# Attention outputs of two key groups packed before the turn, and an output projection of 128 full rows

## The edit

The rescaling writes only the 16 outputs of each head, without the sum and the rows behind it, and places the two key groups side by side in one tile of 32 columns a head pair. That tile is turned back once for each half of the queries, after its second key group, so that all 128 rows hold outputs. The rows of the projection's weights are laid out to match, the zeroed rows and their memset go, and each 128 columns of the projection take one product. The first half's projection now waits for the first half's turn alone.

```diff
-        wo = sb("b_wo", [P, KV, C])
+        wo = sb("b_wo", [P, C])
...
-        o_norm = sb("b_onorm", [P, KV, PX])
+        o_pack = sb("b_opack", [P, 2, HALF // (2 * DK), 2 * DK])
+        o_norm = sb("b_onorm", [P, PX])
...
-            sp.wait_ge(wo_zero, 1)
             wo_rows = dram["L2_attn_Wo"].rearrange("(h e) n -> h e n", e=DK)
             for h in range(HEADS):
-                j = h % GROUP
-                sp.dma_start(wo[32 * j:32 * j + DK, h // GROUP, :], wo_rows[h]).then_inc(wo_loaded, 16)
+                at = 2 * DK * (h % GROUP) + DK * (h // GROUP)
+                sp.dma_start(wo[at:at + DK, :], wo_rows[h]).then_inc(wo_loaded, 16)
...
-            pool.memset(wo[:], 0.0).then_inc(wo_zero, 1)
...
             def out_of(n, g):
-                kv, half = g // 2, g % 2
                 dve.wait_ge(pv_done, STEPS * n + TILES * (g + 1))
-                positive(dve, o_done, 4 * n + g)
+                positive(dve, o_step, 8 * n + 2 * g)
                 nc.vector.transpose(o_flip[:], ps_o[:]).then_inc(o_free, 1)
...
                 dve.wait_ge(o_step, 8 * n + 2 * g + 1)
+                positive(dve, o_done, 2 * (n - 1) + half + 1)
                 nc.vector.tensor_tensor(
-                    block, block, o_scale[:].rearrange("p (b a) -> p b a", a=1)
-                    .broadcast_to([P, HALF // (2 * DK), 2 * DK]), ALU.mult).then_inc(o_step, 1)
-                dve.wait_ge(o_step, 8 * n + 2 * g + 2)
-                nc.vector.transpose(o_norm[:, kv, half * HALF:half * HALF + HALF], o_flip[:]).then_inc(o_done, 1)
+                    o_pack[:, half, :, DK * kv:DK * kv + DK], block[:, :, 0:DK],
+                    o_scale[:].rearrange("p (b a) -> p b a", a=1).broadcast_to([P, HALF // (2 * DK), DK]), ALU.mult
+                ).then_inc(o_step, 1)
+                if kv == KV - 1:
+                    dve.wait_ge(o_step, 8 * n + 2 * g + 2)
+                    nc.vector.transpose(o_norm[:, half * HALF:half * HALF + HALF],
+                                        o_pack[:, half].rearrange("p b r -> p (b r)")).then_inc(o_done, 1)
...
-                    pe.wait_ge(o_done, 4 * n)
+                    pe.wait_ge(o_done, 2 * (n - 1) + half + 1)
                     fill(n, name)
                     for j in range(4):
                         c = half * HALF + j * P
-                        for kv in range(KV):
-                            last = nc.tensor.matmul(
-                                ps_x[:, j * P:(j + 1) * P], o_norm[:, kv, c:c + P], wo[:, kv, :],
-                                start=(kv == 0), stop=(kv == KV - 1))
+                        last = nc.tensor.matmul(ps_x[:, j * P:(j + 1) * P], o_norm[:, c:c + P], wo[:],
+                                                start=True, stop=True)
```

More of the change, by code:

```diff
@@ L671, in attention_stage @@
         passed = sem("b_passed")
-        wo_zero = sem("b_wo_zero")
         stats_done = [sem(f"b_stats_done{k}") for k in range(2)]
```

## The program it belongs to

```python
q = (x @ Wq).reshape(b, s, 8, 16)          # 8 heads of 16
kk = (x @ Wk).reshape(b, s, 2, 16)         # 2 key groups, 4 heads each
v = (x @ Wv).reshape(b, s, 2, 16)
q = q.reshape(b, s, 2, 4, 16)
scores = jnp.einsum('bqkgd,btkd->bkgqt', q, kk) / np.sqrt(16)
attn = jax.nn.softmax(scores, axis=-1)
out = jnp.einsum('bkgqt,btkd->bqkgd', attn, v).reshape(b, s, 128)
t = t + out @ Wo                           # 1024 tokens an image
```

## The kernel as it stood

| | |
|---|---|
| median of 3 runs | 4211.57 us (4209.06 to 4211.8) |
| span of the profiled execution | 4206.3 us |
| TensorE busy | 3331.6 us, 79% |
| VectorE busy | 2957.3 us, 70% |
| ScalarE busy | 2087.9 us, 50% |
| GpSimd busy | 1706.9 us, 41% |
| mean granted TensorE clock | 0.918 |

### Profiler output for the unedited kernel

One profiled execution on the slowest core, in us unless ns is written; L12 is line 12 of the kernel. 1 busy time (PEld: TensorE's weight loads), 2 busy tenths in 40 slices (PEclk: granted clock), 3 DMA queues, 4 the chain that ended last, 5 costly groups with the idle time before them and its releaser, 6 DMA issues. The chain is left out here.

```text
span 4206.3 us, 69039 instructions
## 1 busy us (share of the span) xinstructions
PE 3331.6 (79%) x20397; PEld 1654.1 (39%) x20397; DVE 2957.3 (70%) x6280; ACT 2087.9 (50%) x3690; POOL 1706.9 (41%) x2093
## 2 busy tenths in 40 slices
PE   2479999999999999999955999078887778638883
PEld 0212333333333333333224887045555555425552
DVE  7578888878788887888815666557766677546664
ACT  3326666666666666666644776012222212237772
POOL 2111232333232323333234555246666666437772
PEclk9769999999999999999987999589999999869995
DMA  2011112121101111121003332001111111033336
GB/s 93 19 34 25 27 38 38 38 41 40 38 23 28 40 38 38 40 40 40 12 14 112 104 103 96 13 25 37 38 39 38 37 38 38 25 105 104 103 99 255
DMA packets 122359, 226.27 MB, mean 54 GB/s; under 512 B 36048, under 2 KB 41416, under 8 KB 121880
## 3 DMA queue, kind: packets, MB, share of 16 engines
q1 hardware_dynamic: 82776, 142.33, 13.5%
q0 software_dynamic: 33664, 69.27, 5.2%
q10 hardware_dynamic: 5536, 9.99, 0.6%
HBM read 116.99 MB, written 104.50 MB: 53 GB/s over the span
## 5 line engine op out<-in xcount | busy, mean ns | idle before, releaser
L1224 ACT ACTIVATE b_probs<-b_ps_s 128x512 f32<-128x512 f32 x2048 | 1183.6, 596 | 702.2 <-PE b_ps_s L1268 665.7
L1019 DVE TENSOR_REDUCE b_maxes<-b_ps_m 128x1 f32<-128x1024 f32 x1024 | 1217.2, 1216 | 305.3 <-PE b_ps_m L1256 298.4
L1268 PE MATMUL b_ps_s<-b_qs,b_ks 99*128 99x512 bf16 x2048 | 788.8, 389 | 78.9 <-DMA b_qs<-b_m_parts 35.6
L1256 PE MATMUL b_ps_m<-b_ks,b_qs 96*128 96x512 bf16 x2048 | 637.8, 394 | 66.2 <-DVE b_maxes L1019 47.6
L1280 PE MATMUL b_ps_o<-b_probs,b_vs 128*32 128x512 f32 x4096 | 548.9, 608 | 23.4 <-ACT b_probs L1224 22.8
L1268 PEld LDWEIGHTS b_ps_s<-b_qs,b_ks 99*128 99x128 bf16 x2048 | 198.3, 98 | 875.3 <-ACT b_probs L1224 686.1
L938 POOL DMA_INDIRECT slots_in<-b_xn,b_slot x256 | 251.5, 982 | 393.7 <-ACT b_probs L1224 346.6
L1900 POOL DMA_INDIRECT pair_rows<-e_y_out,e_xin x284 | 283.9, 1000 | 131.6 <-issue 84.7
L2538 POOL DMA_INDIRECT cards_in<-d_cards,d_slot x256 | 252.7, 987 | 180.7 <-DVE d_slot L2816 94.0
L2470 POOL DMA_INDIRECT d_y<-slots_out,d_slot_now x256 | 246.8, 964 | 136.0 <-issue 62.7
L1256 PEld LDWEIGHTS b_ps_m<-b_ks,b_qs 96*128 96x128 bf16 x2048 | 191.7, 100 | 239.7 <-DVE b_maxes L1019 113.7
(11 more groups left out here) (493 smaller groups left out, 6426.8 us busy)
## 6 DMA issues: line engine op xcount, KB each, us to landing
b_qs<-b_q_parts SPq DMA_DIRECT2D x96, 256.0 KB, 8.2
e_xin<-cards_in SPq DMA_DIRECT2D x71, 260.0 KB, 2.8
c_xin<-slots_in SPq DMA_DIRECT2D x71, 256.0 KB, 2.6
slots_out<-c_y_out SPq DMA_DIRECT2D x71, 256.0 KB, 2.0
f_pairs<-pair_rows SPq DMA_DIRECT2D x32, 512.0 KB, 8.1
b_q_parts<-b_qparts SPq DMA_DIRECT2D x16, 768.0 KB, 3.4
a_x<-in_x_dram SPq DMA_DIRECT2D x8, 1024.0 KB, 11.1
out_dram<-f_turned ACTq DMA_DIRECT2D x16, 512.0 KB, 6.6
```

The costliest lines, as they stand in the source:

```text
L1019: nc.vector.tensor_reduce(maxes[:, kv, u:u + 1], ps_m[:, u % 2], AX.X, ALU.max).then_inc(m_free, 1)
L1224: nc.scalar.activation(probs[:, s % PROBS, j * HALF:(j + 1) * HALF], ps_s[:, j % 2], ACT.Exp).then_inc(exp_done, 1)
L1256: last = nc.tensor.matmul(ps_m[:, u % 2, half * HALF:(half + 1) * HALF], qs[0:STACK, buffer, h * PX + qt * P:h * PX + qt * P + P], ks[0:ST ...
L1268: nc.tensor.matmul(ps_s[:, j % 2], ks[0:rows, parity, kv * PX + tt * P:kv * PX + tt * P + P], qs[0:rows, parity, h * PX + half * HALF:h * ...
```

## Timing with the edit

New time over old: 0.9913, so faster.

The changed kernel takes 4174.97 us, median of 4 runs (4172.07 to 4181.88), against 4211.68 us, the median of the kernel before with a fourth run added: a ratio of 0.9913 (95% interval 0.99 to 0.9925), 36.7 us less where 44 were forecast. The profiled execution has a span of 4175.7 us and took 4177.43 us.

A forecast was written before the change was run, and what follows sets the result against it. TensorE was taken to set the pace in the attention stage, with its waits for VectorE's row maxima next. 16 x (2.0 + 0.6) = 42 us plus about 2 for the close: 4211.6 - 44 = 4168 us, 8 in 10 between 4152 and 4186.

The forecast's parts named there:

- TensorE's shorter projection: Attention stage, output projection: one product instead of two per 128 columns takes 2.0 us per image off TensorE's own path.
- shorter waits on VectorE: Attention stage: TensorE's waits for VectorE's row maxima shrink by 0.6 us per image, as rescalings shrink and turns go.
- the close of the last image: End of the last image: a plain chain that loses two short products, about 2 us.
- The sizes of its instructions: VectorE per image: four rescalings shrink from 0.69 to 0.43 us, two of four 0.71 us turns go; 2.5 us.
- its bound of 7 us per image for these waits: Attention stage: TensorE's waits for VectorE's row maxima, 35.3 and 60.8 us in about 14 images of 112 us.
- a transfer that wouldn't move up: Slower case: transfers TensorE awaits once per image (1.4 us) stay put; losing 16 x 0.6 us gives 4221 us; slower 0.02.

## Afterwards

### Why the prediction was right, and where its terms were off

Right in direction and within the range: 4175.0 us where 4168 were forecast with 4152 to 4186. The forecast added 32 us for TensorE's shorter projection, 10 for shorter waits on VectorE and 2 for the close of the last image. The first term held. That the sum came within 7 us is in part luck: the VectorE term was too small for the relief alone and too large beside TensorE's part, the close gave nothing, and a wait that wasn't in the sum took about 15 us back.

**The main cause is TensorE's.** The step was that the halved output projection shortens TensorE's own path by 2.0 us per image. With VectorE's old work put back as instructions whose results nobody reads, so that only the halved projection was left, the kernel took 4177.7 us, 33.1 less than before. The products went from 512 to 256 and from 64.8 to 34.8 us busy, and the start of the second half moved up from 4.63 to 3.74 us behind the first, in every image alike. That step holds for the part alone. With VectorE's relief in place already, it was worth 15.1 us, half of its busy time. With the next image's queries loaded earlier as well it was worth 23.7, of 36.8 that it is then worth without VectorE's relief: the missed load below kept back part of it, and the cause of the rest stays open.

**VectorE's relief was sized from the wrong place.** The sizes of its instructions were right: the rescaling fell from 692 to 425 ns (0.43 estimated), so the half-filled strided form cost no more than the estimate, and half the turns back are gone. The Trainium skill, VectorE: DVE Perf Modes, section on the TRN2 errata, states (N+151)/0.96 ns for an fp32 `tensor_tensor` addition of N elements, found exact at 512 and 2048. For the multiplications here that makes an estimate of 691 ns at 512 and 424 at 256, and the trace agrees with both. But the forecast gave the shorter waits 0.6 us per image, about 10 us, on top of TensorE's. (It took an image for 112 us; in the kernel before they lie 119 us apart, which changes its bound of 7 us per image for these waits by little.) With TensorE's old work put back, as products with zeros, the relief was worth 20.8 us; on top of TensorE's part it was worth 2.7, within the spread of the runs. The waits for VectorE did shrink, from 60.8 and 35.3 us to 36.9 and 18.6 in the stretch from 600 to 2200 us, while another wait grew.

**What the forecast missed is a load that had been just in time.** At step 12 of an image's 32, TensorE starts to use the next image's queries and keys. Before, they came barely ahead: 2.7 us of waits in the whole kernel. The chain that brings them starts at steps 2 to 5 (projection, splitting into parts, two stores, twelve loads), ahead of everything that the change shortens, so it didn't move: the store of the query parts is issued 10.7 us ahead of the first projection half in both kernels, in all images but one. The last two key loads landed 14.8 to 16.4 us behind that half before; after, the wait for them ended 15.3 to 17.3 us behind it. TensorE, left to itself, now ends step 12 about 2.4 us earlier in each image: 0.9 in the stretch of the first half and 1.5 behind the second (13.0 instead of 14.5 us, with the loads out of the way). The wait grew to 38.2 us on the products, and behind it TensorE's granted clock fell, to a mean of 0.76 or less over the next 7 us in ten of 14 images, where the end of step 12 had 1.00 in every image before. With the query loads issued ahead of the keys' store, 4159.6 us were measured, 15.4 less than the change alone, and the clock at step 12 was 1.00 again; the same edit in the kernel before gave 4211.4 against 4210.8, nothing. So the change made this wait, and it took about 15 us of the gain, idle time and clock together; their shares were not measured apart. The forecast did look for a transfer that wouldn't move up, but named the one that TensorE already waited for, the row maxima's (24 waits and 35.6 us before, where it counted one of 1.4 us per image); that one improved, from 35.6 to 11.6 us, because the pause at step 12 gave the maxima's chain through VectorE, GpSimd and DRAM time to get ahead. With the queries loaded earlier, and so without the pause, it returned to 31.6 us.

**The 2 us for the close of the last image didn't come.** The forecast took it for a plain chain of products and sums. VectorE reached the last step of its statistics 6.8 instead of 11.6 us after its last turn of outputs out of PSUM (2135.14 to 2141.92, 2165.60 to 2177.22), but GpSimd, which turns them into scales, was issuing scatters of older work, one each 1.26 us, past that point. GpSimd's timeline of the kernel before:

```profile
2177.32 0.96 POOL L938 DMA_INDIRECT slots_in<-b_xn,b_slot  x1 [0.30 <-issue]
2178.31 0.22 POOL L861 TENSOR_TENSOR b_rstd<-b_mv,b_eps 128x8 f32<-128x8 f32 x1
```

VectorE's last statistics before take 0.64 us from 2177.22 us and end 0.4 us ahead of the last scatter. After, VectorE's timeline has them early:

```profile
2141.92 0.64 DVE L998 BATCH_NORM_AGGREGATE b_mv<-b_stats 128x2 f32<-128x6 f32 x8
```

and GpSimd's gets to them 5 us later:

```profile
2146.59 0.96 POOL L936 DMA_INDIRECT slots_in<-b_xn,b_slot  x1 [0.30 <-issue]
2147.57 0.22 POOL L859 TENSOR_TENSOR b_rstd<-b_mv,b_eps 128x8 f32<-128x8 f32 x1
```

The last score products start 30.5 us earlier than before (2162.90 to 2132.45), GpSimd's scales 30.7, and the whole span is 30.6 us shorter: the close gave nothing that the profile shows. (The profiled execution of after lies 2.5 us above its median; between the medians it is 36.7 us.)

### What to carry to other kernels

Work that is cut from the busiest engine's path is worth its full time only until the next chain that doesn't pass through the cut: look for transfers that land just before they are needed, because a wait of zero in the profile says nothing about its margin. A pause that this brings isn't priced by its idle time alone: here the granted clock fell behind it in most images. Two reliefs of one loop are not to be added before it is known which chain ends behind them; here 21 and 33 us alone made 37 together. And a shorter chain at the end of a stage gains nothing where another engine's queue of older work ends later.

### What was not expected of the hardware

The transfers that TensorE waits for run at about a third of the rate that the same 16 DMA engines reach a moment earlier, with the engines busy all the time. DMA busy share in tenths and GB/s in forty slices of the kernel after, first around the store of the query parts (128 partitions), then around the twelve loads, each of which fills 16 partitions, with a few of GpSimd's scatters among them:

```profile
DMA  0000000599999999800000000000510000000000
GB/s 0 0 0 0 0 0 0 200 428 410 391 410 400 428 419 373 328 0 0 0 0 0 0 0 0 0 0 0 237 55 0 0 0 0 0 0 0 0 0 0
```

```profile
DMA  0469999999899999999999999999995996000000
GB/s 0 173 155 273 155 114 123 155 118 141 100 178 155 150 109 141 150 178 118 100 146 137 141 96 127 146 141 109 118 209 87 319 260 150 9 9 5 14 0 0
```

The store moves 373 to 428 GB/s in full slices, the loads mostly 100 to 180, for some 13 us. The Trainium skill, DMA: Bandwidth & Descriptors, Rules for kernel authors, asks for 128 partitions and at least 1 MiB per DMA for the highest bandwidth; the two rows agree with it in kind, though no run here changed the number of partitions, the size (768 KB against 256 and 64) or the direction alone.
